# The value product of an RWKV channel mix: three float32r passes over split operands, or one float32 matmul over the whole ones

## The diff under test

Each group of three float32r matmuls in `values` becomes one matmul on float32 operands, with the same 128x128 stationary tile of squares and the same 128x256 moving tile of weights. The squares are used as ScalarE writes them, in four buffers (two in `xb`, two in `kg`), and the work of `squares` on VectorE is gone; ScalarE waits for the value product of four blocks before where it waited for VectorE. The weights `wcv` come by a DMA of their own, unsplit, and the splitting of them in the first stage is gone. All other products keep their three passes.

```
@@ -69,7 +69,7 @@
 
 
         w_hi, w_lo = sb("w_hi", [P, WCV0], f32r), sb("w_lo", [P, WCV0], f32r)
-        wcv_hi, wcv_lo = sb("wcv_hi", [P, WCOLS - WCV0], f32r), sb("wcv_lo", [P, WCOLS - WCV0], f32r)
+        wcv = sb("wcv", [P, WCOLS - WCV0])
...
@@ -187,27 +188,19 @@
 
         x2_own = sem("x2_own")
         x2_hi_ready, x2_lo_ready = sem("x2_hi_ready"), sem("x2_lo_ready")
-        kc_done, relu_ready, sq_ready, sq_hi_ready, sq_lo_ready, vv_done = (sem(n) for n in (
-            "kc_done", "relu_ready", "sq_ready", "sq_hi_ready", "sq_lo_ready", "vv_done"))
+        kc_done, relu_ready, sq_ready, vv_done = (sem(n) for n in (
+            "kc_done", "relu_ready", "sq_ready", "vv_done"))
         rc_done, rc_ready, rv_ready, out_ready, stored = (sem(n) for n in (
             "rc_done", "rc_ready", "rv_ready", "out_ready", "stored"))
 
 
-        CHUNKS = [(0, WE0), (WE0, WE0 + 2048), (WE0 + 2048, WCK0), (WCK0, RAW_A), (RAW_A, WCOLS)]
+        CHUNKS = [(0, WE0), (WE0, WE0 + 2048), (WE0 + 2048, WCK0), (WCK0, RAW_A), (RAW_A, WCV0)]
 
         def raw(a, b):
             return raw_a[:, a:b] if b <= RAW_A else raw_b[:, a - RAW_A:b - RAW_A]
 
         def parts(a, b):
-
-            found = []
-            if a < WCV0:
-                e = min(b, WCV0)
-                found.append((w_hi[:, a:e], w_lo[:, a:e], raw(a, e)))
-            if b > WCV0:
-                s = max(a, WCV0)
-                found.append((wcv_hi[:, s - WCV0:b - WCV0], wcv_lo[:, s - WCV0:b - WCV0], raw(s, b)))
-            return found
+            return [(w_hi[:, a:b], w_lo[:, a:b], raw(a, b))]
         N_SPLIT = [len(parts(a, b)) for a, b in CHUNKS]
         SPLIT = [sum(N_SPLIT[:i + 1]) for i in range(len(CHUNKS))]
         LO_SPLIT = SPLIT[4] - N_SPLIT[3]
@@ -235,10 +228,8 @@
 
 
 
-        sq_hi = w_hi[:, WE0:WE0 + 4 * U].rearrange("p (s n) -> p s n", s=4)
-        sq_lo = w_lo[:, WE0:WE0 + 4 * U].rearrange("p (s n) -> p s n", s=4)
         relu = acc[:, 0, :].rearrange("p (s n) -> p s n", s=2)
-        sq = xb[:, :].rearrange("p (s n) -> p s n", s=2)
+        sq = [xb[:, 0:U], xb[:, U:2 * U], kg[:, 0, :], kg[:, 1, :]]
         rc = xn
         xxx = nrm[:, :].rearrange("p (k n) -> p k n", k=KC)
 
@@ -252,6 +243,7 @@
                 if i == 0:
                     for n in range(3):
                         sp.dma_start(be_raw[n * E:(n + 1) * E, :], be).then_inc(be_loaded, 16)
+            sp.dma_start(wcv[:, :], weights[:, WCV0:WCOLS]).then_inc(wcv_loaded, 16)
 
...
@@ -495,20 +487,14 @@
             def values(u, par, j):
 
 
-                pe.wait_ge(sq_lo_ready, HB * u + j + 1)
-                pe.wait_ge(sq_hi_ready, HB * u + j + 1)
+                pe.wait_ge(sq_ready, HB * u + j + 1)
                 if j == 0:
                     from_zero(pe, rv_ready, 2 * (u - 1))
-                hi, lo = sq_hi[:, j % 4, :], sq_lo[:, j % 4, :]
+                col = slice(j * C, (j + 1) * C)
                 for t in range(TU):
                     ps = out_bank[par][t // 2][:, (t % 2) * C:(t % 2 + 1) * C]
-                    ts = slice(t * P, (t + 1) * P)
-                    col = slice(j * C, (j + 1) * C)
-                    mul(ps, hi[:, ts], wcv_hi[:, col], start=(j == 0 and t % 2 == 0), stop=False,
-                        skip_group_check=True)
-                    mul(ps, hi[:, ts], wcv_lo[:, col], start=False, stop=False, skip_group_check=True)
-                    last = mul(ps, lo[:, ts], wcv_hi[:, col], start=False, stop=(j == HB - 1),
-                               skip_group_check=True)
+                    last = mul(ps, sq[j % 4][:, t * P:(t + 1) * P], wcv[:, col],
+                               start=(j == 0 and t % 2 == 0), stop=(j == HB - 1), skip_group_check=True)
                 last.then_inc(vv_done, 1)
 
             def mix(u, par, first=False):
@@ -529,6 +515,7 @@
             pe.wait_ge(hi_split, SPLIT[4])
             pe.wait_ge(lo_split, LO_SPLIT)
             pe.wait_ge(lo_split_3, N_SPLIT[3])
+            pe.wait_ge(wcv_loaded, 16)
             mix(0, 0, first=True)
             mix(1, 1)
             with pe.Fori(1, NU // 2) as i:
@@ -721,11 +708,12 @@
                         h2_read(NU - 1)
                     act.wait_ge(kc_done, HB * u + j + 1)
                     from_zero(act, sq_ready, HB * u + j - 1)
+                    if first and j in (2, 3):
+                        act.wait_ge(sg_ready, 2 * NU)
                     act_fn(relu[:, j % 2, :], kc_bank[j % 2][:, :], ACT.Relu).then_inc(relu_ready, 1)
                     act.wait_ge(relu_ready, HB * u + j + 1)
-                    from_zero(act, sq_lo_ready, HB * u + j - 1)
-                    from_zero(act, sq_hi_ready, HB * u + j - 1)
-                    act_fn(sq[:, j % 2, :], relu[:, j % 2, :], ACT.Square).then_inc(sq_ready, 1)
+                    from_zero(act, vv_done, HB * u + j - 3)
+                    act_fn(sq[j % 4], relu[:, j % 2, :], ACT.Square).then_inc(sq_ready, 1)
                     if j == 4 and not last:
                         x2_split(u + 1, 1 - par)
                 for i in range(2):
@@ -1067,14 +1055,6 @@
                 dve.wait_ge(x2_hi_ready, u + 1)
                 tt(x2_lo[par][:, :, :], xxx, x2_hi[par][:, :, :], ALU.subtract).then_inc(x2_lo_ready, 1)
 
-            def squares(u, j):
-
-                dve.wait_ge(sq_ready, HB * u + j + 1)
-                from_zero(dve, vv_done, HB * u + j - 3)
-                copy(sq_hi[:, j % 4, :], sq[:, j % 2, :]).then_inc(sq_hi_ready, 1)
-                dve.wait_ge(sq_hi_ready, HB * u + j + 1)
-                tt(sq_lo[:, j % 4, :], sq[:, j % 2, :], sq_hi[:, j % 4, :], ALU.subtract).then_inc(sq_lo_ready, 1)
-
             def finish(u, par):
 
                 dve.wait_ge(vv_done, HB * u + HB)
@@ -1085,7 +1065,8 @@
 
             def mix(u, par, first=False, last=False):
                 for j in range(HB):
-                    squares(u, j)
+                    if j >= 2:
+                        dve.wait_ge(sq_ready, HB * u + j - 1)
                     if first and j == 0:
                         add_y(NU - 1)
                         ln2_stats(NU - 1)
```

More of the change, by code:

```diff
@@ L145, in rwkv_moe @@
         w_loaded = [sem(f"w_loaded{i}") for i in range(5)]
+        wcv_loaded = sem("wcv_loaded")
         hi_split, lo_split, lo_split_3 = sem("hi_split"), sem("lo_split"), sem("lo_split_3")
@@ L1068, in x2_low @@
                 tt(x2_lo[par][:, :, :], xxx, x2_hi[par][:, :, :], ALU.subtract).then_inc(x2_lo_ready, 1)
[L1070 to L1076, removed]
             def finish(u, par):
```

## The program it belongs to

```
x  = layernorm(x_in)                        # (4, 1024, 256), float32
...                                         # time mix with the WKV recurrence, added to x
h2 = ln(x, ln2_w, ln2_b)
xx2  = concatenate([h2[:, -1:], h2[:, :-1]], axis=1)
xxx2 = h2 + (xx2 - h2) * ts
kc = xxx2 @ Wck.T                           # 256 -> 1024
rc = sigmoid(xxx2 @ Wcr.T)                  # 256 -> 256
vv = relu(kc) ** 2 @ Wcv.T                  # 1024 -> 256, the value product
out = x + rc * vv                           # plus the top-2 mixture of 8 experts, and x_in
```

## The kernel as it stood

| | |
|---|---|
| median of three runs | 598.61 us (598.34 to 599.83) |
| span of the profiled execution | 594.8 us |
| TensorE matmul busy | 521.7 us (88%), 2,800 instructions |
| VectorE busy | 436.7 us (73%) |
| ScalarE busy | 303.1 us (51%) |
| GpSimd busy | 245.9 us (41%) |
| share of the chain that ended last | TensorE 61%, VectorE 18% |

### Its profile

One profiled execution on the slowest core, in us unless ns is written; L12 is line 12 of the kernel. 1 busy time (PEld: TensorE's weight loads), 2 busy tenths in 40 slices (PEclk: granted clock), 3 DMA queues, 4 the chain that ended last, 5 costly groups with the idle time before them and its releaser, 6 DMA issues.

```text
span 594.8 us, 8884 instructions
## 1 busy us (share of the span) xinstructions
PE 521.7 (88%) x2800; PEld 426.3 (72%) x2800; DVE 436.7 (73%) x1007; ACT 303.1 (51%) x425; POOL 245.9 (41%) x181
## 2 busy tenths in 40 slices
PE   1878787987977987988998987999999999999996
PEld 1656565865855865866766755788989889898985
DVE  2778999898979898998998798675363745546342
ACT  3756354664644664654565455264453544445351
POOL 5175674674664675665655624611010010101001
PEclk9889999999999999999999998899999999999999
DMA  8300100100100100100100000001010110000010
GB/s 311 120 2 0 35 3 0 37 0 1 35 2 0 36 0 1 35 1 0 35 1 0 0 2 0 1 1 37 1 37 0 36 37 0 35 0 35 0 36 35
DMA packets 9406, 14.07 MB, mean 24 GB/s; under 512 B 392, under 2 KB 8736, under 8 KB 8864
## 3 DMA queue, kind: packets, MB, share of 16 engines
q1 hardware_dynamic: 9376, 13.74, 6.5%
HBM read 9.55 MB, written 4.19 MB: 23 GB/s over the span
## 4 chain that ended last, share of the span: by engine, by line
PE 61%; DVE 18%; issue 12%; POOL 5%; ACT 3%; DMA 1%; DVEq 1%; POOLq 0%; ACTq 0%
PE bank L414 8%; PE bank L415 7%; PE bank L416 7%; PE bank L507 5%; PE bank L510 5%; PE bank L509 5%; PE bank L477 3%; PE bank L476 3%; DVE acc L899 3%; PE bank L475 3%; PE bank L310 2%; PE bank L312 2%; PE bank L311 2%; DVE w_hi L1074 1%; PE bank L492 1%
## 5 line engine op out<-in xcount | busy, mean ns | idle before, releaser
L899 DVE SCALAR_TENSOR_TENSOR acc<-bank,gate,acc 128x256 f32<-128x256 f32 x256 | 110.1, 473 | 23.4 <-PE bank L416 22.7
L414 PE MATMUL bank<-w_hi,xnT_hi 128*128 128x512 f32 x256 | 107.1, 419 | 19.2 <-DVE acc L899 19.2
L415 PE MATMUL bank<-w_lo,xnT_hi 128*128 128x512 f32 x256 | 102.6, 401 | 0.0
L416 PE MATMUL bank<-w_hi,xnT_lo 128*128 128x512 f32 x256 | 102.2, 399 | 0.0
L1234 POOL TENSOR_TENSOR keep<-keep,xn 128x512 f32 x16 | 20.4, 1296 | 180.9 <-DVE xn L1084 180.9
L724 ACT ACTIVATE acc<-bank 128x512 f32<-128x512 f32 x64 | 38.3, 598 | 81.4 <-PE bank L477 79.9
L414 PEld LDWEIGHTS bank<-w_hi,xnT_hi 128*128 128x128 f32 x256 | 49.0, 191 | 39.1 <-DVE acc L899 27.9
L507 PE MATMUL bank<-wcv_hi,w_hi 128*128 128x256 f32 x256 | 72.4, 283 | 4.5 <-DVE w_lo L1076 4.5
L1074 DVE CAST w_hi<-xb 128x512 fp32r<-128x512 f32 x64 | 31.3, 489 | 57.8 <-ACT xb L728 57.6
L510 PE MATMUL bank<-wcv_hi,w_lo 128*128 128x256 f32 x256 | 72.1, 282 | 0.0
L509 PE MATMUL bank<-wcv_lo,w_hi 128*128 128x256 f32 x256 | 71.8, 281 | 0.0
(11 more groups left out here) (154 smaller groups left out, 1209.6 us busy)
## 6 DMA issues: line engine op xcount, KB each, us to landing
xb<-x SPq DMA_DIRECT2D x8, 512.0 KB, 3.5
out<-keep SPq DMA_DIRECT2D x7, 512.0 KB, 2.8
keep<-weights SPq DMA_DIRECT2D x2, 1024.0 KB, 8.9
keep<-weights SPq DMA_DIRECT2D x1, 1272.0 KB, 12.5
keep<-weights SPq DMA_DIRECT2D x1, 1032.0 KB, 14.1
keep<-weights SPq DMA_DIRECT2D x1, 776.0 KB, 6.9
out<-keep SPq DMA_DIRECT2D x2, 256.0 KB, 2.1
vec<-vectors SPq DMA_DIRECT2D x1, 75.5 KB, 3.6
```

Of the source, the lines that this page charges most:

```text
L414: mul(ps[:, :], xnT_hi[:, k, ts], wh(col, 2 * C), start=(k == 0), stop=False)
L415: mul(ps[:, :], xnT_hi[:, k, ts], wl(col, 2 * C), start=False, stop=False)
L416: last = mul(ps[:, :], xnT_lo[:, k, ts], wh(col, 2 * C), start=False, stop=(k == KC - 1))
L899: stt(a, moe_bank[f % 3][:, n * C:(n + 1) * C], gate[:, t, 2 * q + n:2 * q + n + 1], a, ALU.mult, ALU.add).then_inc(moe_added, 1)
```

## Forecast, written ahead of the run

TensorE was taken to bound the second stage, so its costs move the end almost one for one: 598.6 + 30 (dearer product) - 4.5 (waits ended) = 624 us. It predicted 625 us, with 610 to 652 us to hold 8 times in 10.

## Timing with the edit

Change in run time: +1.8%.

The changed kernel takes 609.97 us (609.5 to 611.29, four runs) against 599.22 us before (598.34 to 600.38, four runs): 1.0185 times the time before, 95% interval 1.0167 to 1.0204. That is slower, as forecast, by 10.8 us and not by 26; the time lies just under the forecast range of 610 to 652 us. The two profiled executions, with spans of 608.2 and 594.8 us, stand 13.4 us apart.

The account below looks back on a forecast made before the run.

Parts of the forecast that it names:

- The bound: Second stage, 420 to 590 us: TensorE limits it, matmuls busy 165.9 of 170 us, VectorE 86, ScalarE 76.
- the price of the product: Value product, second stage: one float32 matmul costs 0.117 us more than a three-pass group; 30 us over 256.
- four partial products at the pace of the float32r passes: Value product: a float32 matmul makes all four partial products at 0.117 us each, 0.467 us.
- The relief: Second stage: without VectorE's cast and subtraction (31 and 44 us), TensorE saves the 4.5 us it waited for the low part.
- the sum: Whole kernel: 598.6 + 30 - 4.5 = 624 us.
- The further cost that the range allowed for: Value product: float32 weight loads can't hide, 0.10 us exposed in each of 256 matmuls; adds 25 us, near 650 us.
- The rival in which the product gets cheaper: Value product: float32 matmul takes 0.2 us, 0.15 less than the group, saving 38 us: 556 us; chance of faster 0.09.
- The split of the value weights in the first stage: First stage: this work goes as well, worth perhaps a microsecond or two.

## Review

### Why the direction was right and the size wrong

**The bound held.** The forecast said that TensorE bounds the second stage, so that the price of the product moves the end one for one. TensorE was busy for 165.9 of 170 us there before and for 170.0 after, at a granted clock of 1.00 both times. With the splitting off the path in both kernels, the float32 matmul in place of three float32r passes cost 18.6 us (591.4 to 610.0 us); with the splitting kept and waited for in both, it cost 17.1 us (598.2 to 615.3 us). This is the main cause of the measured slowdown: 256 matmuls at 0.43 us in place of 256 groups of three passes at 0.35 us. The starts in the two traces say the same: each block of the second stage (eight of them in each of eight units) takes 3.11 us in place of 2.81, 19.2 us over the 64.

**The step that failed is the size of this term.** The forecast took four partial products at the pace of the float32r passes, 4 x 0.117 = 0.467 us for a tile, 0.117 us more than the group, and 30 us in all. The pace was wrong: a float32 matmul takes 0.43 us, which is 0.08 us more than the group, 19 to 20 us in the traces and 17 to 19 us between the kernels. The count fits, as 0.43 us is four times 0.108; the trace has two instructions and doesn't show the passes one by one. The estimate itself was tested: with the fourth partial product added as one more float32r pass the kernel took 626.0 us, 27.8 more than before, where the float32 matmul with the same splitting kept took 615.3. Four partial products at the pace of float32r do cost nearly 30 us, but the float32 matmul doesn't run at that pace. In the trace before, 512 columns of float32r took 0.233 us and 256 took 0.117, at the granted clock of 1.00, 2.4 GHz, where 256 columns at one for each clock would be 0.107. That the float32r passes took 9% longer than one column for each clock could be worked out from the trace before, and the forecast carried this over to another type without asking whether it belongs to it. With the squares left unsplit and three passes in bfloat16 the kernel took 585.4 us, 6.0 less than with three in float32r, at 0.110 us for a pass: the slower pace goes with float32r.

The Trainium skill (FP8 and Floating Point Precision, TensorE Precision Notes) has true float32 as four passes, high and low parts in all combinations; the measured 0.43 us is four times 256 columns at nearly one for each clock, so the trace agrees with that count. The Trainium skill (TensorE: Matmul & The Clock Gate, Part 2: What happens when you issue a matmul) says that N columns take N cycles; the float32 and bfloat16 passes agree with it within 3% (0.108 and 0.110 us against 0.107). The float32r passes measured 0.117, and there the measurement decides.

**The relief was a little larger than forecast.** The forecast gave the end of VectorE's splitting 4.5 us, the idle time that the profile showed ahead of the value product; this term was too small, and made up some 2 of the 14 us by which the sum missed. With the splitting alone removed the kernel took 591.4 us, 6.8 less than before; with it alone put back into the changed kernel, 615.3 us, 5.3 more. The 75 us of VectorE's work were worth no more than that, since TensorE waited for it only nine times, twice in the first of the eight units and once in each other. The idle column undercounts such a wait: it begins at the modelled end of the matmul before, 0.4 us after its start, where the next could have started after 0.23. From start to start the nine waits of the trace before cost 6.9 us.

**The further cost that the range allowed for did not appear.** Its upper part, near 650 us, was for float32 weight loads that can't hide. The loads are there (two of 190 ns for each float32 matmul), but the matmul's 0.43 us has no room for an exposed one, if four passes of 0.107 us fill it. The rival in which the product gets cheaper, at the pace of the float32 transposes, fell too: 128 columns of a transpose took 0.10 us in the trace before (238.50 to 239.29 us for eight), which would make 0.20 us for 256, and the product of two float32 operands took 0.43.

**The sum.** Forecast: 598.6 + 30 - 4.5 = 624 us. With 18.6 and 6.8 us in place of 30 and 4.5 it comes to 610.4, against 610.0 measured; but those two terms come from runs that share the kernel without splitting, so their sum gives 610.0 by construction and is no test. The test is the traces: 64 blocks at 0.30 us more, less 6.9 us of waits, make 12.3 us, where the medians are 10.8 us apart and the two profiled spans 13.4. The split of the value weights in the first stage, for which the forecast allowed a microsecond or two outside the sum, brought no visible gain: the first matmul of the second stage starts at 377.2 us before and at 377.9 us after.

### What to carry to other kernels

Where TensorE bounds a stage, weigh a replacement of split float32r products by passes and by the pace of each type: one float32 matmul was four passes of 0.108 us, three float32r ones were three of 0.117, so the unsplit product took 22% longer and saved only waits. Work that leaves another engine is worth the time for which the bounding engine waited for it, read from start to start and not from the idle column: here 7 of 75 us. Take a price for one type from rows of that type; where there are none, divide a known pass by columns and clock first, to see what of it belongs to the type.

### What the runs showed of the hardware that had not been expected

- A float32r pass is slower for each column than a bfloat16 or float32 one: 0.117 us against 0.110 and 0.108 for 256 columns. It isn't a fixed cost of an instruction or of its weight load: 512 columns of float32r take 0.233 us (568.96 to 570.36 us for six, before), twice the 0.117 us of 256, with one load for each instruction either way, so the excess grows with the columns. A float32 instruction, with a load of 0.19 us as the others, takes 0.215 us (1.72 us for eight). Why float32r is slower, by its fetch or otherwise, was not isolated.
- A float32 matmul is two instructions in the trace, each with a weight load of its own: 512 records of 379 ns, 0.215 us apart. That each makes two passes is worked out from this time, twice 0.107 us for 256 columns, and isn't seen.
- VectorE's first cast of a unit, in units 1 to 7, took 0.9 to 1.15 us in place of 0.42, while GpSimd made its additions. These rows of VectorE's timeline before are the first casts of units 3, 5 and 6, and the one that follows the last of them:

```profile
461.38 0.98 DVE L1074 CAST w_hi<-xb 128x512 fp32r<-128x512 f32 x1 [1.46 <-ACT xb L728]
...
513.59 0.97 DVE L1074 CAST w_hi<-xb 128x512 fp32r<-128x512 f32 x1 [1.46 <-ACT xb L728]
...
539.46 1.15 DVE L1074 CAST w_hi<-xb 128x512 fp32r<-128x512 f32 x1 [1.30 <-ACT xb L728]
...
541.25 0.42 DVE L1074 CAST w_hi<-xb 128x512 fp32r<-128x512 f32 x1
```

  The 0.5 to 0.7 us that such a cast lost is most of the wait of its unit. That GpSimd is the cause is read from the overlap in the trace alone; no run moved its additions away. The two waits of unit 0 are another matter: they come before GpSimd's first addition, at 407.40 us, with casts of 0.42 and 0.41 us that stood behind other work of VectorE. The Trainium skill (SBUF — State Buffer, Who interferes with whom) says that GpSimd and a cast of VectorE in a two-port mode lock each other out for a whole instruction; these rows fit it. In all seven units the cast ends 0.28 or 0.29 us after GpSimd's second addition, though it began 0.5 to 0.9 us before that addition ended: in unit 7 the additions end at 563.82 + 2.54 = 566.36 us and the cast at 565.62 + 1.03 = 566.65; in unit 3, at 459.51 + 2.56 = 462.07 and 461.38 + 0.98 = 462.36.
